# Expert tiles: 16 in a loop turn instead of 4, 71 tiles instead of 72, and a new order at the end of the expert stage

## What was changed

The number of tiles `ST` falls from 72 to 71; the scratch tensor of sorted rows keeps 72 tiles (`RT`). The loop of the expert stage takes 16 tiles in a turn (`TILES`) and covers tiles 4 to 51 in three turns; the steps behind it are straight code. On TensorE the first half of the first scores and the first value product of the seam body are placed ahead of the last tile's `project`. On VectorE the statistics of sequence 15 move from the seam body to the start of the expert stage, and the first `project` waits for the first of their operations. On ScalarE the seam body copies the second value product ahead of the output scale (`out_rstd`) of sequence 15, and bodies 16 and 17 become straight code.

```diff
-ST = NT + E
+ST = NT + E - 1
+RT = NT + E
+TILES = 16
...
         def staggered(stages, eng):
             low, high = -3, ST + 1
-            start, end = NS, (ST - NS) // NS * NS
+            start, end = NS, NS + (ST - 2 * NS) // TILES * TILES
...
-            with eng.Fori(start // NS, end // NS) as i:
-                for q in range(NS):
-                    step(NS * i + q, q, False)
+            with eng.Fori(0, (end - start) // TILES) as i:
+                for q in range(TILES):
+                    step(TILES * i + (start + q), (start + q) % NS, False)
...
-            for k in range(ST - 2 * NS, ST):
-                exchange(k, k % NS, True)
+            for k in range((ST // NS - 2) * NS, ST):
+                exchange(k, k % NS, k + 2 * NS >= ST)
...
                 arguments(b, k, 0, first)
-                scores(b, k, 0, first, (0,))
-                r_u(b, k, (0,))
+                if not seam:
+                    scores(b, k, 0, first, (0,))
+                    r_u(b, k, (0,))
                 scores(b, k, 0, first, (1,))
...
                 def project(k, q):
+                    if isinstance(k, int) and k == 0:
+                        pe.wait_ge(ln_step, 4 * HALF - 3)
+                    if isinstance(k, int) and k == ST - 1:
+                        pe.wait_ge(xT_done, ST)
+                        scores(HALF, 0, 0, False, (0,))
+                        r_u(HALF, 0, (0,))
...
-                pe.wait_ge(xT_done, ST)
...
                 exps(b, k, 0, first)
                 if one:
                     loglam(c)
+                if isinstance(b, int) and b == HALF:
+                    u_out(b, 1)
                 if not first:
                     out_rstd(b - 1)
-                u_out(b, 1)
+                if not (isinstance(b, int) and b == HALF):
+                    u_out(b, 1)
...
-            with act.Fori(HALF // 2, NB // 2 - 1) as i:
+            body(HALF, 0)
+            body(HALF + 1, 1)
+            with act.Fori(HALF // 2 + 1, NB // 2 - 1) as i:
...
                 if not first:
-                    statistics(b - 1)
+                    if not seam:
+                        statistics(b - 1)
...
-                staggered(((-1, output), (3, later(scale_rows)), (2, rows_turned)), dve)
+                for k in range(2):
+                    rows_turned(k, k)
+                    scale_rows(k + 2, k + 2)
+                statistics(HALF - 1)
+                staggered(((-1, output), (3, later(scale_rows, 4)), (2, later(rows_turned))), dve)
```

More of the change, by code:

```diff
@@ L224, in build, with later @@
         ybank = [acc[:, 2, :], misc[:, 2, 0:D]]
-        def later(stage):
+        def later(stage, first=2):
             def run(k, q):
-                if not (isinstance(k, int) and k < 2):
+                if not (isinstance(k, int) and k < first):
                     stage(k, q)
@@ L411, in build @@
         out_dram = out.rearrange("(n p) d -> p n d", p=P)
-        rows_dram = nc.dram_tensor("rows_by_slot", (ST * P, XW), F32, kind="Internal").ap()
+        rows_dram = nc.dram_tensor("rows_by_slot", (RT * P, XW), F32, kind="Internal").ap()
         v_dram = nc.dram_tensor("values_by_level", (NPL, TW, VC, TP), F16, kind="Internal").ap()
@@ L450, in zero_rows @@
             def zero_rows(b):
-                sp.dma_start(rows_tiles[:, b * ST // SENT0:(b + 1) * ST // SENT0, :],
-                             rowst[:, 0:1, :].broadcast_to([P, ST // SENT0, XW])).then_inc(zeroed, 16)
+                sp.dma_start(rows_tiles[:, b * RT // SENT0:(b + 1) * RT // SENT0, :],
+                             rowst[:, 0:1, :].broadcast_to([P, RT // SENT0, XW])).then_inc(zeroed, 16)
             def expert_weights(e):
@@ L1603, in _ @@
             for q in range(NS):
-                pool.wait_ge(y_out[q], 16 * (ST // NS))
+                pool.wait_ge(y_out[q], 16 * len(range(q, ST, NS)))
             body(HALF, HALF // 2, 0, False)
```

## The computation

```python
xn = _layernorm(x)
# attention, for each head
A = scores * decay * lamw                    # [256, 256], causal
y = einsum('bhts,bshd->bthd', A, v)
attn = layernorm(y @ Wo.T + xn) * ln_g + ln_b
# experts: one expert e for each row
logits = einsum('btd,ed->bte', rms(xn), gate_w)
top1_idx, top1_score = argmax(softmax(logits)), max(softmax(logits))
h  = silu(einsum('btd,df->btf', rms(xn), W1[e]) + b1[e])   # 128 -> 512
ye = einsum('btf,fd->btd', h, W2[e]) + b2[e]               # 512 -> 128
out = x + attn + where(top1_idx == e, ye) * top1_score
```

## Baseline

| | us |
|---|---|
| time, median of 3 runs | 772.12 (771.39 to 772.32) |
| time of the profiled execution | 770.07 |
| its span | 768.2 |
| TensorE busy in the span | 735.6 (96%) |
| VectorE busy | 559.6 (73%) |
| ScalarE busy | 547.3 (71%) |
| GpSimd busy | 498.3 (65%) |

### Profiler output for the unedited kernel

One profiled execution on the slowest core, in us unless ns is written; L12 is line 12 of the kernel. 1 busy time (PEld: TensorE's weight loads), 2 busy tenths in 40 slices (PEclk: granted clock), 3 DMA queues, 4 the chain that ended last, 5 costly groups with the idle time before them and its releaser, 6 DMA issues.

```text
span 768.2 us, 23902 instructions
## 1 busy us (share of the span) xinstructions
PE 735.6 (96%) x6940; PEld 671.0 (87%) x6940; DVE 559.6 (73%) x1315; ACT 547.3 (71%) x1643; POOL 498.3 (65%) x906
## 2 busy tenths in 40 slices
PE   5798999999999999999999999999999999999996
PEld 3577889999899899899999998899989999999995
DVE  5668998888888778755455444677877777777866
ACT  4677788888888887755555556577777777777664
POOL 1223448777877877447777775377777777777685
PEclk9999999999999999999999999899999999999999
DMA  6776445433434433332222221233333333333342
GB/s 254 242 200 171 125 116 151 117 111 110 113 113 123 122 95 85 81 86 67 70 66 66 69 66 31 69 90 91 90 92 92 102 100 96 97 98 93 89 109 63
DMA packets 105451, 81.12 MB, mean 106 GB/s; under 512 B 10056, under 2 KB 95549, under 8 KB 104899
## 3 DMA queue, kind: packets, MB, share of 16 engines
q1 hardware_dynamic: 101315, 72.11, 34.4%
q0 software_dynamic: 4096, 8.53, 4.1%
HBM read 45.74 MB, written 34.86 MB: 105 GB/s over the span
## 4 chain that ended last, share of the span: by engine, by line
PE 84%; DVE 8%; DMA 3%; issue 2%; ACT 2%; SPq 0%; DVEq 0%; ACTq 0%
PE acc L727 20%; PE arg L792 9%; PE misc L593 8%; PE misc L595 7%; PE misc L594 7%; PE arg L699 6%; PE sc L593 5%; PE sc L595 5%; PE sc L594 5%; PE acc L802 4%; PE misc L802 4%; DVE att L1179 1%; DMA val<-gates_by_part 1%; PE sc L784 1%; DMA values_by_level<-p 1%
## 5 line engine op out<-in xcount | busy, mean ns | idle before, releaser
L948 ACT ACTIVATE expo<-arg,negG 128x128 f32<-128x128 f32 x768 | 208.3, 383 | 52.0 <-PE arg L699 50.3
L727 PE MATMUL acc<-u,att 128*128 128x128 f32 x1536 | 190.2, 277 | 0.1
L727 PEld LDWEIGHTS acc<-u,att 128*128 128x128 f32 x1536 | 179.9, 192 | 0.6 <-ACT logit L899 0.4
L1179 DVE TENSOR_TENSOR att<-sc,expo 128x512 f32<-128x512 f32 x192 | 123.3, 683 | 15.5 <-ACT expo L948 8.3
L1017 ACT ACTIVATE att<-arg,b1t 128x128 f32<-128x128 f32 x288 | 82.0, 368 | 61.3 <-PE arg L792 61.3
L858 ACT CAST z_p<-misc 128x512 fp32r<-128x512 f32 x128 | 75.0, 586 | 51.3 <-PE misc L595 43.7
L1132 DVE TENSOR_TENSOR z_p<-misc,z_p 128x512 fp32r<-128x512 f32 x128 | 85.2, 684 | 17.9 <-ACT z_p L858 17.5
L1455 POOL TENSOR_TENSOR idle<-idle 1x1 f32<-1x1 f32 x194 | 38.9, 200 | 88.4 <-ACT rstd L866 39.9
L593 PE MATMUL sc<-z_p,xT_p 128*128 128x512 f32 x192 | 81.5, 424 | 0.1
L792 PE MATMUL arg<-att,w1cur 128*128 128x128 f32 x576 | 77.3, 277 | 1.1
L593 PE MATMUL misc<-xT_p,m_p 128*128 128x256 f32 x256 | 77.0, 301 | 0.6 <-DVE z_p L1132 0.6
(11 more groups left out here) (170 smaller groups left out, 1664.0 us busy)
## 6 DMA issues: line engine op xcount, KB each, us to landing
values_by_level<-p SPq DMA_DIRECT2D x64, 217.7 KB
val<-values_by_level SPq DMA_DIRECT2D x64, 217.7 KB
rows_by_slot<-rowst SPq DMA_DIRECT2D x4, 1188.0 KB, 7.3
xs<-rows_by_slot SPq DMA_DIRECT2D x72, 66.0 KB, 1.8
y_by_slot<-got SPq DMA_DIRECT2D x72, 64.0 KB, 1.5
out<-base SPq DMA_DIRECT2D x32, 128.0 KB, 1.9
w<-in_xT SPq DMA_DIRECT2D x2, 1024.0 KB, 8.4
wstage<-in_w SPq DMA_DIRECT2D x1, 2048.0 KB, 9.6
```

Of the source, the lines that this page charges most:

```text
L727: mm = nc.tensor.matmul(acc[:, qt, :], att[:, n, h, :], u[:, ks, h * D:(h + 1) * D], start=(h == 0 and n < 2), stop=(h == H - 1 and n != 1))
L948: ins = nc.scalar.activation(expo[:, m, h, :].rearrange("p (a c) -> p a c", a=2), arg[:, :, h, :], ACT.Exp, bias=negG[:, k, ks, h:h + 1])
L1179: nc.vector.tensor_tensor(att[:, n, 4 * half:4 * half + 4, :], sc[:, half], expo[:, m, 4 * half:4 * half + 4, :], ALU.mult).then_inc(mult_ ...
```

## On the chip

The edit saved 1.3% of the run time.

The changed kernel took 761.99 us (median of 4 runs, 760.18 to 764.36) against 772.22 us for the kernel before (4 runs, 771.39 to 775.02). The ratio is 0.9869 with a 95% interval of 0.9845 to 0.9893: 10.2 us less, between 8.3 and 12.0 us by the interval. The profiled execution took 762.86 us, its span is 760.7 us.

The account below looks back on a forecast made before the run. TensorE was taken to bound the kernel where the change acts. Gains of 3.7 + 1.9 + 0.6 + 2.3 + 3.0 less 0.5 gave 11.0 us, from 772.1 to about 761 us; range 757.5 to 765.5.

Parts of the forecast that it names:

- The turns: Expert stage: TensorE idles about 0.28 us in each of 16 loop turns; 16 tiles a turn removes 13, saving 3.7 us.
- The rival, 780 us: Expert stage: fresh code makes the gap, so straight code pays 0.28 us in each of 71 tiles; slower had 0.06.
- The tile: Expert stage: TensorE runs tiles without waiting at 1.90 us each, so one tile less removes 1.9 us.
- The wait of the last projection: Seam: TensorE's 0.58 us wait for VectorE is filled by scores and value product put ahead, counted as 0.6 us.
- The long wait and the clock: Seam: the last value product's 2.33 us wait goes, and the clock no longer falls, saving some 3.0 us more.
- The copy ahead of the scale: Seam, ScalarE: copying before the output scale, with statistics early, removes the value product's 2.33 us wait.
- The short wait for ScalarE's first exponentials: Seam: the exponentials still end some 0.4 us after TensorE would want them, so a short wait stays.
- The 0.5 us at the start: Expert stage start: seven VectorE statistics operations delay the third tile's turned rows, losing about 0.5 us.

## Looking back

### Why the prediction was right

The kernel was forecast at 761 us, 11 us faster, and measured at 762.0 us, 10.2 us faster. The main cause of the gain is that two stalls of TensorE went, the wait behind the output statistics at the end of the expert stage (5.3 us in the trace, with the low clock behind it) and the wait for GpSimd's copies at its loop turns (2.9 of 3.9 us for all turns), and with them one whole tile (1.9 us).

**The turns, forecast 3.7 us.** TensorE sat idle a little in every turn of four tiles, and three turns of 16 tiles were to take most of it away. The size held: from the first projection (by `W2`) to the last hidden product (by `W1`) the stage fell from 136.75 to 130.97 us, 5.78 us, of which 1.90 us are the tile and 3.88 us the turns. The forecast left open which engine's turn it was, and the profile's word "issue" does not tell. It was GpSimd's: with its loop alone at 16 tiles a turn the stage fell by 2.91 us and the kernel took 768.85 against 772.23 us, and with the loops of TensorE, VectorE and ScalarE at 16 tiles it stayed at 136.75 us. In the trace of before GpSimd runs its weight copies in order, and each copy of `W1` ends only some 0.2 us before it is needed; a turn delays one by 0.40 us. A turn of the three other loops costs TensorE about 0.06 us and shows only when GpSimd's is gone.

**The rival, 780 us.** By it the gap came from code that is reached for the first time and not from the jump, so that straight code would pay it in every tile. It fell. In the changed kernel, where the last 19 tiles are straight code, TensorE was busy for all 18.88 us from 450 us to the last hidden product. Behind the first projection a few late steps are left in the whole stage, at most 0.35 us each and about 1.1 us in sum.

**The tile, forecast 1.9 us.** One step of the stage is 1.90 us and one step went.

**The wait of the last projection, forecast 0.6 us.** The first scores and the first value product of the seam body, put ahead of it, were to fill it. With these two alone put back behind it the wait returned as 0.58 us, and the stretch from the last hidden product to the scores of the seam body's third and last unit grew from 11.98 to 12.73 us. The products are worth 0.75 us, a little more than the wait that they fill.

**The long wait and the clock, forecast 2.3 and 3.0 us.** The last value product of the seam body waited 2.33 us, and the work behind it ran at a low clock. From the last hidden product to the third unit's scores 18.07 us passed before. With the statistics alone moved to the start of the expert stage 12.73 us pass, 5.34 us less: 2.33 us are the wait, and most of the remaining 3.0 us is the work behind it, which took 6.40 us and now takes 3.56 us. The window before, with busy time and count of TensorE, its weight loads, VectorE, ScalarE and GpSimd, then granted clock, DMA share and GB/s:

```profile
482.00:487.00 5.00, 5.00 (x32) 3.81 (x33) 2.74 (x6) 3.17 (x10) 2.19 (x3) 0.50 0.17 44
```

The granted clock of 0.50 is the lower of the clock's two levels, 1.2 and 2.4 GHz. From 480 to 490 us the mean, 0.66 before, is 1.00 with the statistics moved and in the changed kernel. The 3.0 us were read from one trace, and that is in part luck: with the seam as it was but GpSimd's loop at 16 tiles the same wait was followed by only about 1.8 us of loss. The Trainium skill, TensorE: Matmul & The Clock Gate, section Part 1: The HAM clock gate, describes a hardware monitor that sets the engine's clock by how busy the engine has been of late, half of the full clock when it was idle; the trace agrees, with matmul steps of 0.43 us behind the 2.33 us wait and 0.23 us elsewhere.

**The copy ahead of the scale.** The forecast named the order on ScalarE, where the copy of the second value product stood behind the output scale, beside the statistics as a cause. The new order alone gained 3.30 us in that stretch: the one long wait became waits of 1.30 and 0.29 us and the granted clock stayed at 1.00. With the statistics early it gains nothing (12.74 against 12.73 us). So it was not needed.

**The short wait for ScalarE's first exponentials, forecast 0.4 us.** It is 0.30 us.

**The 0.5 us at the start, forecast as a loss.** The moved statistics were to delay the third tile's turned rows on VectorE. This is the step that failed. From the first hidden product to the third it is 3.57 us before and after. VectorE sat idle there, and the statistics (eight operations; the forecast counted seven) fit in. VectorE's first wait for a projection before:

```profile
334.62 0.29 DVE L1380 TENSOR_TENSOR got<-acc,b2row 128x128 f32<-128x128 f32 x1 [2.23 <-PE acc L802]
```

The timeline of VectorE in the changed kernel:

```profile
335.33 0.28 DVE L1383 TENSOR_SCALAR xf<-xs 128x128 f32<-128x128 f32 x1
335.61 0.42 DVE L1207 TENSOR_TENSOR o<-acc,xn_all 128x256 f32<-128x256 f32 x1
...
337.61 0.16 DVE L1203 SCALAR_TENSOR_TENSOR odev<-odif,osum 128x2 f32<-128x2 f32 x1
337.68 0.34 DVE L1387 TENSOR_SCALAR att<-sc,rmsw 128x128 f32<-128x128 f32 x1
...
339.19 0.29 DVE L1394 TENSOR_TENSOR got<-acc,b2row 128x128 f32<-128x128 f32 x1 [1.17 <-PE acc L811]
```

They take 2.2 us (335.61 to 337.77) and not the 3.0 us that they took at the seam. The third tile's rows (337.68 to 338.02) are ready before its hidden product at 338.98 us, which cannot come earlier anyway: the first projection waits 0.44 us for ScalarE.

**The sum.** The terms gave 11.0 us; the two stretches gained 11.87 us in the traces; and the median fell by 10.2 us, with an interval of 8.3 to 12.0 us that holds both. The seam's part is confirmed by pieces: 5.33 us with the statistics and the copy moved and 0.75 us for the early products, against 6.09 us in all. Whether part of the 1.7 us between 11.87 and 10.2 us is a real loss is not shown. In the two profiled executions the work ahead of the expert stage, which the change does not touch, took 4.58 us longer after it; over eight traces with the same work there it differs by 5.2 us. It does not go with what was changed (332.68 us with statistics and copy moved, 335.79 and 337.91 us with nearly the whole change, 336.93 us with the copy alone), and it is larger than any one term.

### What to carry to other kernels

An idle time that the profile puts down to "issue" can be a late producer on another engine: look which operation of another engine ends just ahead of it, and lengthen the loops one engine at a time to see whose turn it is. Work that is short but sits in order ahead of what the bottleneck waits for should go to where its engine is idle; here eight small operations cost 5.3 us at the seam, low clock included, and nothing 140 us earlier. When executions spread by more than the effect, compare stretches between fixed marks on the bottleneck's timeline.

### What was not expected of the hardware

The price of the same wait differs with the clock. With GpSimd's loop alone at 16 tiles, the value product waited 2.34 us as before (2.33 us), yet the stretch from the last hidden product to the third unit's scores took 16.86 us and not 18.07 us: fewer operations ran at half speed, and the mean clock of the window was 0.83 and not 0.66.

```profile
480.51 0.50 PE L593 MATMUL misc<-n_p,xT_p 128*128 128x512 f32 x1 [2.34 <-ACT u L955]
```

```profile
480.00:490.00 10.00, 9.49 (x71) 8.09 (x71) 5.63 (x11) 7.99 (x23) 2.73 (x5) 0.83 0.26 67
```

And with the copy alone put ahead of the scale, TensorE had waits of 0.49, 1.30 and 0.29 us in the same stretch and the granted clock stayed at 1.00, so that 3.30 us were gained though the waits there shrank by only 0.74 us, from 0.49 and 2.33 us.

GpSimd's turn of a loop delayed its next operation by 0.40 us, of which 0.28 us reached TensorE; the turns of the three other engines cost TensorE some 0.06 us. Which part of GpSimd's turn takes the time is not shown.
